# The order of TensorE's work in the last stage of a spectral and a 3x3 convolution: transpositions of two banks ahead of their waves

### What is the reference?

```
# _gn: 32 groups of 2 channels, mean and variance over the image
u_ft = rfft2(_gn(x), axes=(1, 2))
out_ft = 0
out_ft[:, :32,  :32, :] = einsum('bxyi,ioxy->bxyo', u_ft[:, :32,  :32], w_pos)
out_ft[:, -32:, :32, :] = einsum('bxyi,ioxy->bxyo', u_ft[:, -32:, :32], w_neg)
x = x + irfft2(out_ft, s=(256, 256), axes=(1, 2))
x = x + conv3x3(_gn(x), kernels)          # stride 1, padding 1, 64 -> 64 channels
```

### Which lines change?

The function that made one bank is cut into two. In each block TensorE now transposes the pixels of both banks, then makes the waves of both, then the row transform's bank if there is one, and then the four conv products. The first bank of a half image of the next image (block 19 of an image) keeps its old place between the products.

```diff
-            def y_bank(g):
-                b, n = divmod(g, NY)
+            def y_pixels(g):
                 m = g // 4
                 if g % 4 == 0:
                     pe.wait_ge(x_in[m % XU], m // XU * 32 + 32)
-                if n % (NY // 2) == 0:
-                    pe.wait_ge(t_lo, b * NTB + (NHB + n // (NY // 2) * NHB) + GIVEN)
                 pe.wait_ge(y_evac, g + 1)
                 pe.wait_ge(v_sum, g - 1 + SLOT)
                 bank = Y0 + g % 2
...
+            def y_waves(g):
+                b, n = divmod(g, NY)
+                if n % (NY // 2) == 0:
+                    pe.wait_ge(t_lo, b * NTB + (NHB + n // (NY // 2) * NHB) + GIVEN)
+                bank = Y0 + g % 2
                 for k in range(2):
                     r = 4 * n + 2 * k
                     for f in (fi_hi, fi_lo):
...
             for g in range(NF):
-                y_bank(g)
+                y_pixels(g)
+                y_waves(g)
             for k in range(NBLK):
                 b = k // NB
                 for g in banks_at(k):
-                    y_bank(g)
+                    y_pixels(g)
+                for g in banks_at(k):
+                    y_waves(g)
+                late = k % NB == T_LATER
+                if t_bank_at(k) and not late:
+                    t_bank(*t_bank_at(k))
                 for i in range(NP):
                     product(k, i)
                     if i == 1:
...
-                        if t_bank_at(k):
+                        if t_bank_at(k) and late:
                             t_bank(*t_bank_at(k))
```

### Where does the old version spend its time?

One profiled execution on the slowest core, in us unless ns is written; L12 is line 12 of the kernel. 1 busy time (PEld: TensorE's weight loads), 2 busy tenths in 40 slices (PEclk: granted clock), 3 DMA queues, 4 the chain that ended last, 5 costly groups with the idle time before them and its releaser, 6 DMA issues.

```text
span 2946.0 us, 74739 instructions
## 1 busy us (share of the span) xinstructions
PE 2607.9 (89%) x30635; PEld 2234.9 (76%) x30635; DVE 2529.0 (86%) x3759; ACT 1608.7 (55%) x2075; POOL 1127.3 (38%) x903
## 2 busy tenths in 40 slices
PE   5999997445489899999989998999999899999999
PEld 1443433344379899899989998998999899989998
DVE  5777775644389999999999999999999999999998
ACT  4677764111256456555556565555556556555654
POOL 3344333212034444434444343444344444434444
PEclk9999999678689999999999999999999999999999
DMA  9999997999627455645645574565547446645553
GB/s 279 331 327 316 302 304 198 312 357 359 159 73 173 111 136 135 165 123 130 173 115 137 130 176 120 126 154 139 136 123 187 115 116 156 154 123 128 138 150 109
DMA packets 1141840, 530.03 MB, mean 180 GB/s; under 512 B 541332, under 2 KB 1131156, under 8 KB 1138452
## 3 DMA queue, kind: packets, MB, share of 16 engines
q1 hardware_dynamic: 1095092, 437.41, 55.6%
q10 hardware_dynamic: 37760, 58.72, 6.8%
q0 software_dynamic: 8672, 29.37, 2.7%
HBM read 370.25 MB, written 155.19 MB: 178 GB/s over the span
## 4 chain that ended last, share of the span: by engine, by line
issue 35%; POOL 22%; DVE 8%; PE 8%; ACT 0%; POOLq 0%; DVEq 0%; ACTq 0%
POOL b_vb L1185 14%; POOL b_m L1193 8%; PE ps L851 6%; DVE b_zl L1117 2%; PE ps L825 1%; PE ps L819 1%; DVE b_ob L1131 1%; DVE b_ob L1136 1%; DVE b_vb L1112 1%; DVE b_xm L1007 1%; DVE b_ob L1132 1%; DVE b_vb L1113 1%; ACT b_zh L952 0%; DVE b_xm L1017 0%; PE ps L799 0%
## 5 line engine op out<-in xcount | busy, mean ns | idle before, releaser
L1185 POOL TENSOR_TENSOR b_vb<-b_yb 128x512 f32<-128x512 f32 x512 | 545.2, 1085 | 1199.2 <-ACT b_yb L942 1080.7
L1117 DVE SCALAR_TENSOR_TENSOR b_zl<-b_vb,b_sc,b_zh 128x1024 f16<-128x1024 f32 x512 | 659.6, 1313 | 62.9 <-ACT b_zh L952 54.6
L851 PE MATMUL ps<-b_wh,b_zh 128*128 128x192 f16 (+2 forms) x6080 | 628.3, 240 | 63.3 <-DVE b_ob L1136 46.3
L952 ACT ACTIVATE b_zh<-b_vb,b_sc 128x1024 f16<-128x1024 f32 x512 | 576.4, 1144 | 189.4 <-DVE b_vb L1113 181.3
L851 PE MATMUL ps<-b_wl,b_zh 128*128 128x192 f16 (+2 forms) x6080 | 624.1, 239 | 0.0
L851 PE MATMUL ps<-b_wh,b_zl 128*128 128x192 f16 (+2 forms) x6080 | 623.8, 239 | 0.0
L851 PEld LDWEIGHTS ps<-b_wh,b_zh 128*128 128x128 f16 x6080 | 493.8, 98 | 120.1 <-DVE b_ob L1136 51.2
L942 ACT ACTIVATE b_yb<-ps 128x512 f32<-128x512 f32 x512 | 305.5, 598 | 494.3 <-PE ps L825 485.8
L851 PEld LDWEIGHTS ps<-b_wl,b_zh 128*128 128x128 f16 x6080 | 499.0, 99 | 24.8
L851 PEld LDWEIGHTS ps<-b_wh,b_zl 128*128 128x128 f16 x6080 | 498.7, 98 | 24.8
L1136 DVE SCALAR_TENSOR_TENSOR b_ob<-ps,b_sc,b_ob 128x512 f32<-128x512 f32 x512 | 382.9, 748 | 22.5 <-PE ps L851 0.5
(11 more groups left out here) (158 smaller groups left out, 3019.7 us busy)
## 6 DMA issues: line engine op xcount, KB each, us to landing
room<-x SPq DMA_DIRECT2D x256, 512.0 KB, 5.7
b_xt<-x SPq DMA_DIRECT2D x256, 512.0 KB, 6.7
out<-b_ob SPq DMA_DIRECT2D x256, 512.0 KB
b_om<-modes_o ACTq DMA_DIRECT2D x32, 512.0 KB, 6.4
modes_o<-m_o POOLq DMA_DIRECT2D x64, 192.0 KB, 6.3
modes_x<-a_xc POOLq DMA_DIRECT2D x8, 1024.0 KB, 5.9
room<-L_conv_w_pos_r SPq DMA_DIRECT2D x2, 4096.0 KB, 31.1
room<-L_conv_w_pos_i ACTq DMA_DIRECT2D x2, 4096.0 KB, 35.7
```

The lines of the kernel that those rows point to most:

```text
L851: last = nc.tensor.matmul(ps[:, CV + i, (row + q0) * C:(row + q1) * C], z[:, pair % RING, part, :], w[:, part, q0:q1, :].rearrange("p q o ...
L952: nc.scalar.activation(z_slot(zh, g), v_slot(g), ACT.Copy, scale=of("rstd", g // NY)).then_inc(z_hi, 1)
L1117: v.scalar_tensor_tensor(z_slot(zl, g), v_slot(g), of("rstd", g // NY), z_slot(zh, g), ALU.mult, ALU.subtract).then_inc(z_lo, 1)
L1185: nc.gpsimd.tensor_tensor(vb[:, g % 4, :, 0:2, :], cols[:, :, :, 0:PH], cols[:, :, :, 1:1 + PH], ALU.subtract)\
```

### How fast was the old version?

| Engine | busy us | share of the span |
|---|---|---|
| TensorE matmul | 2607.9 | 89% |
| VectorE | 2529.0 | 86% |
| ScalarE | 1608.7 | 55% |
| GpSimd | 1127.3 | 38% |

### Faster or slower?

Change in run time: -0.33%.

The changed kernel takes 2938.84 us (median of 18 executions, 2928.24 to 2944.24) beside 2947.68 us for the kernel before in the same measurement (18 executions, 2945.01 to 2950.13): a ratio of 0.9967, 95% interval 0.9958 to 0.9976. It is faster by 0.3 to 0.5%.

A forecast was written before the change was run, and what follows sets the result against it. TensorE was taken to set the last stage's period, with VectorE nearly as full. 20 - 4 - 5 us plus a few for the bank's switch gave about 15 us less: 2931 us, range 2915 to 2950.

The forecast's parts named there:

- The switch from transpositions to waves: TensorE, last stage: first wave behind transpositions costs 0.08 us extra, met once per block instead of twice; 20 us saved.
- In the blocks with extra work of VectorE the saving wouldn't be returned: A fifth of the blocks, with VectorE's work for the next image, don't return the 0.08 us; 4 us off.
- The bank's delay of the first product: Row transform's bank ahead of the first conv product: VectorE's low parts start about 1.1 us later, a shift only.
- It is paid once for each run of banks: The shift costs once per run of eight blocks, as TensorE waits where VectorE has extra work; 15 x 0.3 = 5 us.
- A few us for the bank's own switch: Row transform's bank, moved ahead of the first conv product, may save a little of its own switch; a few us.
- The cut of the function: Function making one bank, split in two: the prediction has no term for it at the last stage's start.
- The strongest other side: VectorE gets no room back and most of 120 x 1.1 us is paid; 2990 us if half; slower given 0.15.

The follow-up runs named there:

- The first four experiments: GpSimd waiting, kernel before: 2939.32 us; the same, changed kernel: 2938.28; kernel before with only transpositions put together: 2937.41; with only the bank moved: 2942.74.
- the last two: Changed kernel with VectorE's long operations waiting for GpSimd's differences: 2951.93 us; changed kernel once more, unaltered: 2931.73 us.

### Why was the prediction nearly right in its number and wrong in its reason?

The main cause of the gain is not on TensorE. In the kernel before, GpSimd's differences of neighbouring pixels start 0.14 us ahead of VectorE's first long operation for the next image, and the two long operations of an image take 2976 and 2943 ns. In the changed kernel they take 2225 and 2232 ns. The later copy of the first bank lets VectorE's first one start 0.20 us ahead of the differences. Its second one now starts 0.89 us behind the first of GpSimd's two differences (2551.73 and 2552.62 us in the trace) and not 1.17 us (2568.01 and 2569.18), when the second difference, 1.02 us behind the first, was already there. Seven images save 10.2 us of VectorE, in blocks 15 and 16 of an image, where TensorE waits for VectorE; these two blocks shrink from 18.11 to 16.68 us together, 7 x 1.43 = 10.0 us, of which the next two give 1.6 us back (19.45 to 19.68 us).

Four runs show it as the cause. With TensorE's old order, and GpSimd made to wait until the long operations are done, the kernel fell from 2946.84 to 2939.32 us. With that same wait the changed order took 2938.28 us, which is no difference that can be told from the old order. With the transpositions put together and the bank left in its place, the long operations took 2226 and 2221 ns and the kernel 2937.41 us. With the bank moved and the transpositions left in two groups, they stayed at 2986 and 2944 ns and the kernel took 2942.74 us; both runs have some 3 us of gain at the start of the last stage besides. A fifth run, with the changed order and the long operations made to wait for the differences, took 2951.93 us, but its waits left VectorE idle for 19.8 us on top; it shows that VectorE's time in these blocks counts, and not what the order of the starts alone is worth.

The Trainium skill, "SBUF — State Buffer", "Who interferes with whom", says that a VectorE instruction with two SBUF inputs contends with a GpSimd instruction that reads SBUF, and "Issue order, not op shape, decides who blocks." This case's traces agree: the operation with two SBUF inputs takes 2.98 us when it starts 0.14 us behind GpSimd and 2.22 us when it starts 0.20 us ahead; GpSimd's two differences take 4.02 and 3.93 us beside it, in place of 2.04. This contention is called the port below.

Point by point:

- **The switch from transpositions to waves, 0.08 us in each of 256 blocks, 16 of the 20 us kept: this step failed.** The distance from one block's transpositions to the next is 7.16 us after and 7.17 before in blocks without a bank. The prediction took the 0.20 us from the first wave's start to the second's as the price of a switch, and didn't add up the stretch that the change rearranges. A block's two groups of four transpositions took 0.39 and 0.36 us up to their first waves, the group of eight takes 0.83, which is 0.08 more than both; what one first wave fewer saves is spent there. From the first transposition to the first conv product the changed kernel needs 1706.28 - 1704.42 = 1.86 us, the kernel before 1.87 us. With the transpositions put together and nothing else, the blocks with a bank stayed at 8.38 us, those without at 7.16, and of the blocks only 15 and 16 got shorter.
- **In the blocks with extra work of VectorE the saving wouldn't be returned, 4 us off the sum: the reverse.** Among these are the blocks where the time was won: 15 and 16 by the port, and 19 to 21 by the bank's place. In 19 to 21 TensorE had waited for VectorE 14 times, 15.4 us, ahead of the second product; made ahead of the products, the bank fills that wait, and the three blocks fall from 28.35 to 27.58 us, 7 x 0.77 = 5.4 us.
- **The bank's delay of the first product is a shift and not a price for each block: right.** ScalarE's wait for the first product rose from 0.74 to 1.92 us, and the blocks with a bank still take 8.36 us in place of 8.38.
- **It is paid once for each run of banks, 15 x 0.3 = 5 us: right in size, not in place.** The prediction saw it where VectorE has extra work for the next image. It is paid in the first block behind a run, which has none; this block grows from 7.18 to 7.45 us, 15 x 0.27 = 4.1 us, and the trace shows the wait, 0.24 us for VectorE's centre rows.
- **A few us for the bank's own switch: 0.02 us in each block, some 2 us.** The bank ahead of the products, as the only change, took 2942.74 us against 2946.84, 0.9985 (0.9976 to 0.9995), which is the net of all that the bank does (blocks 19 to 21, the blocks behind the runs, and this) and of some 3 us where the stage starts.
- **The cut of the function was put at nothing.** It lets the first bank's transpositions start ahead of the wait for the row transform, and from the last bank of that transform to the second block pass 27.3 us in place of 30.5, once in the whole program.
- **The strongest other side, half of 120 x 1.1 us lost at every bank,** didn't come, for the reason given: the products of the next block have room.

So a forecast of 15 us less met 9 to 16 us less by luck. Two wrong terms offset each other: 16 us at the switch that are not there, and 10 at the port with 5 in blocks 19 to 21 and 3 at the start of the stage that were not seen. What the rows show, 10.0 + 5.4 + 2 - 4.1 - 1.6 + 3.2 = 14.9 us, is near the 16.2 us between the two profiled spans. The prediction had the long operations' blocks in view but read only TensorE and the chain behind its products; VectorE's groups by form with their 2976 ns, beside 2225 ns for the same line where GpSimd is idle (the first of the eight images, ahead of the blocks), would have named what was to be had.

What stays open is the rest of the spread. The executions of the changed kernel lie between 2928 and 2944 us, its two profiled ones are both near 2931, and no trace of one near 2940 is at hand. It goes with TensorE's clock: the six shortest of the 18 have a mean granted clock of 0.960 and a mean time of 2931.0 us, the six longest 0.956 and 2942.7 us. The kernel before shows no such relation in 26 executions (0.962 in its shortest third, 0.9615 in its longest). As an estimate from these clocks, 0.004 of 2930 us is 12 us if TensorE's work set all of the time, which is the size of the spread; where the clock is lost in the long executions, and whether that is what makes them long, no run shows. The first four experiments ran on one chip and the last two on another, so a difference between chips isn't excluded either. What such a loss looks like, the traces do show. This is the changed kernel's timeline behind one wait of 3.27 us for VectorE:

```profile
1355.70 0.62 PE L855 MATMUL ps<-b_wh,b_zh 128*128 128x192 f16 x6 [3.27 <-DVE b_ob L1146]
...
1357.28 1.04 PE L855 MATMUL ps<-b_wh,b_zh 128*128 128x192 f16 x6
...
1359.84 1.23 PE L816 MATMUL ps<-cst,b_xt 128*128 128x128 f32 x8
```

and behind the same wait, one image later:

```profile
1620.91 0.62 PE L855 MATMUL ps<-b_wh,b_zh 128*128 128x192 f16 x6 [3.27 <-DVE b_ob L1146]
...
1623.57 1.07 PE L816 MATMUL ps<-cst,b_xt 128*128 128x128 f32 x8
```

The same products take 4.14 us the first time and 2.66 us the second. The busy time and granted clock in windows of the changed kernel (window, us, TensorE busy and instructions, clock, DMA share, GB/s):

```profile
1358.00:1359.80 1.80, 1.80 (x16) 0.50 0.91 266
1620.90:1623.50 2.60, 2.59 (x34) 1.00 0.12 39
```

In the first window the clock is granted at half, 1.2 GHz, 1.6 us after the wait at the latest. By the groups of six products of over 0.8 us in the timelines there are 10 such stretches in the execution before and 10 in the changed one, 8 to 12 in four of the experiments, so at about 1.5 us each they move these profiled executions by some 3 us to either side and don't explain the gain.

### What carries over to other kernels?

Before pricing a switch on a pipelined engine, add up the whole stretch that is rearranged, from the first start to the next block's first start: a slower first instruction may only be the tail of the one ahead of it. When a reordering shifts another engine's work by some tenths of a microsecond, look on VectorE and GpSimd for operations on SBUF that start close together: which of the two starts first decided most of the 9 us here, and a wait that fixes this order gave 7.5 us without the reordering. Then look where an engine already waits, since work moved into that wait can be free in part: here 15.4 us of waits went, and with the bank as the only change 7.4 us came back in others.

### What was not expected of the hardware?

- VectorE's operation of 2225 ns took 2976 ns with GpSimd's difference 0.14 us ahead of it, and 2225 ns with the difference 0.20 us behind it. The wait for the other engine stands in the duration, with no idle time ahead of it, so that neither the waits nor the chain name it.
- Eight fp32 transpositions in a row took 0.83 us up to the next matmul, two groups of four 0.39 and 0.36 us.
- Behind the same wait of 3.27 us TensorE's clock was granted at 1.00 in one image and fell to 0.50 in another, which cost 1.48 us.
